# Weights of a decoder's attention stages loaded during earlier stages, and the first context tile moved to the head of the queue

**Trace summary.** One profiled execution on the slowest core, in us unless ns is written; L12 is line 12 of the kernel. 1 busy time (PEld: TensorE's weight loads), 2 busy tenths in 40 slices (PEclk: granted clock), 3 DMA queues, 4 the chain that ended last, 5 costly groups with the idle time before them and its releaser, 6 DMA issues. The chain is left out here.

```text
span 2199.8 us, 34289 instructions
## 1 busy us (share of the span) xinstructions
PE 1681.7 (76%) x12397; PEld 1496.6 (68%) x12397; DVE 1566.5 (71%) x2410; ACT 1269.9 (58%) x2420; POOL 808.8 (37%) x427
## 2 busy tenths in 40 slices
PE   5465748655669996989999988996888835999980
PEld 2355546455567775989999976775777725999970
DVE  3998989989957775447767565664877664677656
ACT  4576766856536664447888633332555515888860
POOL 2988887898710000240000153442333343000005
PEclk8786878776789998999999998997999967999995
DMA  5001000000010002035666329001000016666623
GB/s 180 29 30 39 30 29 29 30 29 29 20 39 11 10 6 85 25 103 197 213 223 217 114 87 319 0 0 40 11 11 10 1 60 239 221 211 208 221 92 107
DMA packets 91810, 195.70 MB, mean 89 GB/s; under 512 B 16848, under 2 KB 66640, under 8 KB 80016
## 3 DMA queue, kind: packets, MB, share of 16 engines
q1 hardware_dynamic: 73952, 165.86, 22.7%
q0 software_dynamic: 6144, 16.79, 2.4%
q10 hardware_dynamic: 11568, 11.14, 1.5%
HBM read 150.37 MB, written 43.38 MB: 88 GB/s over the span
## 5 line engine op out<-in xcount | busy, mean ns | idle before, releaser
L87 PE MATMUL e_u<-e_xnt_lo,e_w_hi 128*128 128x256 f32 (+1 forms) x800 | 255.6, 319 | 33.1 <-DVE e_w_lo L2209 14.6
L384 PE MATMUL m_ps_t<-ident,m_h 128*128 128x128 f32 x512 | 102.4, 366 | 214.5 <-DVE m_h L686 184.4
L88 PE MATMUL e_a<-e_w_hi,e_hid_lo 128*128 128x256 f32 x928 | 263.1, 283 | 0.0
L87 PE MATMUL e_a<-e_w_lo,e_hid_hi 128*128 128x256 f32 x928 | 263.0, 283 | 0.0
L89 PE MATMUL e_a<-e_w_hi,e_hid_hi 128*128 128x256 f32 x928 | 262.9, 283 | 0.0
L88 PE MATMUL e_u<-e_xnt_hi,e_w_lo 128*128 128x256 f32 (+1 forms) x800 | 242.6, 303 | 0.0
L89 PE MATMUL e_u<-e_xnt_hi,e_w_hi 128*128 128x256 f32 (+1 forms) x800 | 242.0, 302 | 0.0
L384 PEld LDWEIGHTS m_ps_t<-ident,m_h 128*128 128x128 f32 x512 | 81.7, 189 | 228.3 <-DVE m_h L686 197.1
L1759 DVE TENSOR_TENSOR e_hid_lo<-e_hid,e_hid_hi 128x256 fp32r<-128x256 f32 (+1 forms) x216 | 108.8, 504 | 173.8 <-ACT e_hid_hi L1575 171.6
L671 DVE RECIPROCAL m_quot<-m_quot 128x512 f32<-128x512 f32 x64 | 212.8, 3331 | 27.6 <-POOL m_quot L266 27.3
L1568 ACT ACTIVATE e_hid<-e_u,e_b 128x256 f32<-128x256 f32 (+1 forms) x216 | 116.0, 537 | 139.2 <-PE e_u L89 137.1
(11 more groups left out here) (391 smaller groups left out, 4755.8 us busy)
## 6 DMA issues: line engine op xcount, KB each, us to landing
e_raw<-in_e_W SPq DMA_DIRECT2D x90, 1024.0 KB, 4.8
m_b_all<-m_rows SPq DMA_DIRECT2D x32, 512.0 KB, 3.7
regions<-zeros SPq DMA_DIRECT2D x1, 16384.0 KB, 53.4
sorted_out<-e_block_out ACTq DMA_DIRECT2D x42, 256.0 KB, 2.2
e_block_in<-regions SPq DMA_DIRECT2D x23, 256.0 KB, 3.2
e_b<-in_e_b SPq DMA_DIRECT2D x45, 128.0 KB, 5.0
sorted_in<-zeros SPq DMA_DIRECT2D x1, 4864.0 KB, 18.3
e_block_in<-sorted_in SPq DMA_DIRECT2D x19, 256.0 KB, 5.4
```

Source lines behind the costliest of these rows:

```text
L87: nc.tensor.matmul(out, lh, rl, start=first, stop=False, skip_group_check=skip)
L88: nc.tensor.matmul(out, ll, rh, start=False, stop=False, skip_group_check=skip)
L384: last = nc.tensor.transpose(ps_t[:, b // 2, left:left + P], h[:, at, k, c, b * P:(b + 1) * P], ident[:])
```

**Starting point.**

| | us |
|---|---|
| median of three runs | 2202.71 (2199.92 to 2202.73) |
| profiled execution, its time | 2201.66 |
| profiled execution, span | 2199.8 |
| first cross attention, first DMA issue | 627.29 |
| self attention, first DMA issue | 1314.95 |
| second cross attention, first DMA issue | 1523.79 |
| median issue to landing: 256 KB weight Wo of cross attention | 3.5 |
| the same: 64 KB causal mask, the last load of the masked stage | 5.4 |
| the same: 512 KB Wq / 1024 KB Wkv of self attention | 3.5 / 6.6 |
| an issue on the SyncE queue | 0.43 |

**Computes.**

```python
x += mamba(ln(x))                                  # layer 0: state space scan
x += cross_attention(ln(x), context, x0 weights)   # 16 heads of 16
x += mixture(ln(x))                                # 2 shared experts, 4 routed, top 2
x += self_attention(ln(x), Wq, Wkv, Wo)            # layer 1: 8 heads of 64, l2-normed q, k
x += cross_attention(ln(x), context, x1 weights)   # with a causal and a padding mask
x += routed_experts(ln(x))                         # 8 experts, layer norm of the result

def cross_attention(Q, C):
    q, k, v = Q @ Wq.T + bq, C @ Wk.T + bk, C @ Wv.T + bv
    p = softmax(q @ k.T / 4 + masks)               # per head
    return (p @ v) @ Wo.T + bo
```

**Modification.** A tile `next_w` of 8 KB per partition is kept for the whole program. Self attention's Wq goes into it at the end of the mixture's loads, and the second cross attention's four weights go into it during self attention, once Wq is split. The first cross attention uses the same tile and still loads its weights at its own start. In both cross attentions the first context tile is now issued ahead of everything, and weights and small loads have separate semaphores.

```diff
+def cross_weights(core):
+    return [core.next_w[:, i * KT * DM:(i + 1) * KT * DM].rearrange("p (k d) -> p k d", k=KT) for i in range(4)]
+
+def load_cross(core, sp, w, name):
+    for t, n in zip(cross_weights(core), ("Wq", "Wk", "Wv", "Wo")):
+        sp.dma_start(t, w[f"{name}_{n}"]).then_inc(core.loaded[name], 16)
...
 def cross_attention(core, w, name, masked):
-        raw = [sb(n, [P, KT, DM]) for n in ("w_q", "w_k", "w_v", "w_o")]
+        raw = cross_weights(core)
...
-        LOADS = 9 + 2 * masked
+        SMALL = 5 + 2 * masked
+        w_loaded = core.loaded[name]
...
             def _(sp):
-                for t, n in zip(raw, ("Wq", "Wk", "Wv", "Wo")):
-                    sp.dma_start(t[:], w[f"{name}_{n}"]).then_inc(s["w_loaded"], 16)
-                sp.dma_start(b_q[:], w[f"{name}_bq"]).then_inc(s["w_loaded"], 16)
+                sp.wait_ge(s["cn_turned"], 1)
+                sp.dma_start(context[:], w["context"][:, 0:UB, :]).then_inc(s["cn_loaded"], 16)
+                if not masked:
+                    load_cross(core, sp, w, name)
+                sp.dma_start(b_q[:], w[f"{name}_bq"]).then_inc(s["small_loaded"], 16)
...
-                with sp.Fori(0, UNITS) as t:
+                with sp.Fori(1, UNITS) as t:
...
             def _(ac):
-                ac.wait_ge(s["w_loaded"], 16 * LOADS)
+                ac.wait_ge(w_loaded, 64)
                 for i, (t, (hi, lo)) in enumerate(zip(raw, split)):
                     nc.scalar.activation(hi[:], t[:], ACT.Copy).then_inc(s["w_high"], 1)
...
                 nc.scalar.preload_act_table(ACT.Exp)
+                ac.wait_ge(s["small_loaded"], 16 * SMALL)
                 ac.wait_ge(s["side_set"], 1)
...
-                    dve.wait_ge(s["w_loaded"], 16 * LOADS)
+                    dve.wait_ge(w_loaded, 64)
                     split_low(core, dve, [t[:] for t in raw], split, s["w_high"], s["w_low"])
+                    dve.wait_ge(s["small_loaded"], 16 * SMALL)
                     nc.vector.tensor_scalar(b_scaled[:], b_q[:], HD ** -0.5, None, ALU.mult).then_inc(s["side_set"], 1)
...
 def mixture(core, w, name, shared, routed):
                 load_set(SETS - 1, slice(1, 2))
+                sp.dma_start(core.next_w[:, 0:KT * 512].rearrange("p (k d) -> p k d", k=KT), w["a_Wq"]
+                             ).then_inc(core.loaded["a_Wq"], 16)
...
 def self_attention(core, w):
-                for t, n in zip(raw, ("Wq", "Wkv", "Wo")):
+                for t, n in zip(raw[1:], ("Wkv", "Wo")):
                     sp.dma_start(t[:], w[f"a_{n}"]).then_inc(s[f"{n}_loaded"], 16)
                 clear_blocks(core, sp, core.regions, core.blocks_cleared)
+                sp.wait_ge(s["w_low"], 1)
+                load_cross(core, sp, w, "x1")
...
-                    ac.wait_ge(s[f"{('Wq', 'Wkv', 'Wo')[i]}_loaded"], 16)
+                    ac.wait_ge((core.loaded["a_Wq"], s["Wkv_loaded"], s["Wo_loaded"])[i], 16)
```

More of the change, by code:

```diff
@@ L788, in ps @@
             return ctx.enter_context(nc.psum_tensor(f"{name}_{n}", [P, GT], F32))
-        raw = [sb(n, [P, KT, DM]) for n in ("w_q", "w_k", "w_v", "w_o")]
-        split = [(sb(f"hi{i}", t.shape, F32R), sb(f"lo{i}", t.shape, F32R)) for i, t in enumerate(raw)]
+        raw = cross_weights(core)
+        split = [(sb(f"hi{i}", [P, KT, DM], F32R), sb(f"lo{i}", [P, KT, DM], F32R)) for i in range(len(raw))]
         s_q, s_k, s_v, s_o = split
@@ L822, in cross_attention @@
         ps_t, ps_o, ps_h, ps_p = ps("t"), ps("o"), ps("h"), ps("p")
-        names = ("w_loaded w_high w_low side_set variance_ready scale_ready cn_loaded cn_turned cn_high "
+        names = ("small_loaded w_high w_low side_set variance_ready scale_ready cn_loaded cn_turned cn_high "
                  "cn_low k_ready k_taken v_ready v_taken xn_ready bias_added xn_turned xn_high xn_low q_ready q_scaled "
@@ L863, in _ @@
             def _(sp):
-                for t, n in zip(raw, ("Wq", "Wk", "Wv", "Wo")):
-                    sp.dma_start(t[:], w[f"{name}_{n}"]).then_inc(s["w_loaded"], 16)
-                sp.dma_start(b_q[:], w[f"{name}_bq"]).then_inc(s["w_loaded"], 16)
[L867 to L870, removed]
+                sp.wait_ge(s["cn_turned"], 1)
[3 more added lines that the diff above has]
+                sp.dma_start(b_q[:], w[f"{name}_bq"]).then_inc(s["small_loaded"], 16)
+                sp.dma_start(b_k[:], w[f"{name}_bk"]).then_inc(s["small_loaded"], 16)
+                sp.dma_start(b_v[:], w[f"{name}_bv"].partition_broadcast(P)).then_inc(s["small_loaded"], 16)
+                sp.dma_start(b_o[:], w[f"{name}_bo"].partition_broadcast(P)).then_inc(s["small_loaded"], 16)
+                sp.dma_start(side[:], w["side"]).then_inc(s["small_loaded"], 16)
                 if masked:
-                    sp.dma_start(padded[:], w["padding"].partition_broadcast(P)).then_inc(s["w_loaded"], 16)
-                    sp.dma_start(causal[:], w["causal"]).then_inc(s["w_loaded"], 16)
-                with sp.Fori(0, UNITS) as t:
+                    sp.dma_start(padded[:], w["padding"].partition_broadcast(P)).then_inc(s["small_loaded"], 16)
+                    sp.dma_start(causal[:], w["causal"]).then_inc(s["small_loaded"], 16)
+                with sp.Fori(1, UNITS) as t:
                     sp.wait_ge(s["cn_turned"], t + 1)
@@ L882, in _ @@
                 inverse_deviation(core, pool, s["variance_ready"], s["scale_ready"])
-                pool.wait_ge(s["w_loaded"], 16 * LOADS)
+                pool.wait_ge(s["small_loaded"], 16 * SMALL)
                 def front(t):
@@ L2316, in ps @@
             return ctx.enter_context(nc.psum_tensor(f"a_ps_{n}", [P, GT], F32))
-        raw = [sb("w_q", [P, KT, INNER]), sb("w_kv", [P, KT, 2 * INNER]), sb("w_o", [P, JT, DM])]
-        split = [(sb(f"hi{i}", t.shape, F32R), sb(f"lo{i}", t.shape, F32R)) for i, t in enumerate(raw)]
+        raw = [core.next_w[:, 0:KT * INNER].rearrange("p (k d) -> p k d", k=KT), sb("w_kv", [P, KT, 2 * INNER]),
+               sb("w_o", [P, JT, DM])]
+        split = [(sb(f"hi{i}", shape, F32R), sb(f"lo{i}", shape, F32R))
+                 for i, shape in enumerate(([P, KT, INNER], [P, KT, 2 * INNER], [P, JT, DM]))]
         s_q, s_kv, s_o = split
@@ L2338, in self_attention @@
         ps_s, ps_o = ([ps(f"{n}{i}") for i in range(2)] for n in "so")
-        names = ("Wq_loaded Wkv_loaded Wo_loaded w_high w_low consts_set variance_ready scale_ready xn_ready xn_turned xn_high xn_low "
+        names = ("Wkv_loaded Wo_loaded w_high w_low consts_set variance_ready scale_ready xn_ready xn_turned xn_high xn_low "
                  "q_ready k_ready v_ready q_copied k_copied v_copied squares_ready squares_summed norm_ready unit_ready "
@@ L2716, in decoder @@
         state_space(core, w)
+        core.next_w = core.keep("next_w", [P, 4 * KT * DM])
+        core.loaded = {n: core.sem(f"loaded_{n}") for n in ("x0", "a_Wq", "x1")}
         cross_attention(core, w, "x0", masked=False)
```

**After the run.** The kernel needs nearly the same time, 0.36% less.

The changed kernel takes 2193.59 us (median, 2190.67 to 2197.07) against 2202.72 us of the kernel before in the same comparison (2198.39 to 2204.32): ratio 0.9964, 95% interval 0.9952 to 0.9975, so 5.5 to 10.6 us faster. The profiled execution has a span of 2191.4 us, 8.4 us less than before.

A forecast was written before the change was run, and what follows sets the result against it. The prediction took the change to act only at three stage starts, where every engine waits for loads; gains of 1.5 + 1.7 + 6 = 9.2 us (0.4%) gave 2193.8 us, range 2189.5 to 2198.5.

The forecast's parts named there:

- 1.5 us from the first cross attention: First cross attention's start: ScalarE's splits wait for the four weights alone and start 1.6 us earlier; gain 1.5 us.
- 1.7 from self attention: Self attention's start: Wkv, at the head of the queue, lands near 1320.2 instead of 1321.96; gain 1.7 us.
- 6 from the second cross attention: Second cross attention's start: splits run during small loads, the mask lands earlier, the scaled bias comes 5 to 7 us earlier; 6 taken.
- Nothing was given back: All three stage starts: none of the gain is lost, since the moved loads run where the DMA engines have room.
- the landing of Wo: First cross attention: Wo goes out some 0.5 us later behind the context and lands 3.5 us after that, near 632.6.
- the small loads were to cost nothing: First cross attention: small loads land near 634.8 while the splits still run, so they cost nothing.
- The way to the other side: Last 660 us: less TensorE rest, clock 2% lower, costs 13 us, gives 2207 us; slower by over 0.2%: chance 0.04.

**Why the prediction was right in its sum, and where a step failed.**

The forecast was 2193.8 us (2189.5 to 2198.5), as a sum of 1.5 us from the first cross attention, 1.7 from self attention and 6 from the second cross attention. Measured: 2193.59 us against 2202.72, ratio 0.9964 (0.9952 to 0.9975). (The three terms taken from 2202.71 give 2193.5 and not 2193.8; nothing hangs on the difference.)

- **Main cause, the second cross attention.** The stage went from 242.18 to 235.40 us, 6.8 of the 8.4 us between the two profiled spans. Before, ScalarE and VectorE waited for eleven loads, four weights and seven small ones, the last of them the causal mask, 10.07 us into the stage, and only then split the weights; the scaled bias, which the first context copy needs, came at 13.66 us. Now the weights are there, the splits run while the small loads are under way, and the bias comes at 7.78 us, 5.9 us earlier; 6 was forecast, from the same wait. The splits themselves ended 7.0 us into the stage, 1.2 later than forecast, since VectorE reached them only at 4.5 us, behind its layer norm; as the mask came later still, that cost nothing. The first scores with the mask added (the first masked score) came 5.8 us earlier. With this part of the change alone the stage took 235.8 us and the kernel 4.9 us less than before (2.9 to 7.0). The stage's last 1 us beyond the start was not forecast. From 64 to 84 us into the stage the granted clock was 0.94 before and 1.00 after, in the next 20 us 0.98 and 0.95; nothing shows that the change moved these dips, so they aren't counted as its work.
- **The gain is not of one part.** With the weights loaded at the stage's own start it took 238.35 us; with the splits made to wait for the small loads again 239.10; with the context behind the small loads 239.29; three profiles with the whole part lie at 235.35 to 235.83. Each part undone alone gives back 3.0, 3.7 and 3.9 us in one profile each, together 10.5, more than the 6.8 that all bring: the three chains (weights and splits, small loads, context and its transposes) run side by side, and the last one to end sets the start. The prediction had given the whole to the early weights and their separate wait, and had left the context's place out of the sum. It does matter, in part through TensorE's clock: with the context last, TensorE's first product of the context with a weight came 1.24 us later, but the first masked score 2.95 us, with the clock at 0.50 (1.2 GHz) in the products of the context with Wv (the V products), and the stage ended 3.9 us later. So 1.24 of the 3.9 us are shown as a wait and about 1.6 as a slower clock, which no other profile has in that place; 0.9 stay open.
- **Self attention.** The forecast was that Wkv at the head of the queue lands 1.7 us earlier. It landed in 5.3 us in place of 6.6 and was issued 0.4 us sooner, the first K product came 1.7 us earlier after the stage's start, the stage took 207.16 us in place of 208.82, and 206.9 to 207.4 us in the four other kernels that kept this part (209.36 in the one that loaded Wq at the stage's start again). Nothing was given back. The Trainium skill, page "DMA: Bandwidth & Descriptors", section "Rules for kernel authors", advises to issue a DMA early and to wait on its semaphore late; the trace agrees: Wq was issued at 1230.10 us and needed 6.2 us to land, and was used at 1316.83.
- **The step that failed: the first cross attention.** It was forecast to gain 1.5 us, since ScalarE no longer waits for the side table and the small loads were to land, at no cost, while the splits still ran. It took 220.94 us against 220.71, and 220.60 and 220.68 in two other kernels with the same code there. Two terms were wrong. First, the landing of Wo, which the splits wait for: it was put at 3.5 us from issue to landing, as before; it took 4.7 us, went out 0.2 us later than put, and the first split began 0.3 us earlier (in three other profiles 0.7 to 0.8 us), not 1.6. The context ahead is one part of this: with the context put behind again the first split began at 5.5 us in place of 6.2 to 6.7. It is not all: with the context behind, Wo took 4.2 us in two kernels, against 3.4 before the change, though in one of them this stage's loads and waits stood as before and only the tile that the weights go to was another. Where these 0.8 us come from is open. Second, the small loads were to cost nothing, but the side table, the last of them, releases GpSimd's addition of a bias to the stream, and that ran beside VectorE's splits. It did so before the change too, where the first split took 1.11 us in place of the 0.69 that it takes alone; after it, with the split begun first, it took 1.76. With that addition made to wait for the splits, the four took 2.50 us in place of 3.57 and the stage 219.78 us. The bias came at 10.92 us against 10.58 before: 1.3 us of the forecast 1.6 were missing by Wo's landing and some 0.65 by the dearer collision, and the start came out 0.3 us later instead of earlier.
- **On the collision.** The Trainium skill, page "SBUF — State Buffer", section "SBUF: two separate sides", says that VectorE with two inputs in SBUF and a GpSimd operation that reads SBUF share one port pair as an exclusive lock, so that one blocks while the other runs. The trace agrees in that the two stretched each other (0.69 to 1.76 us, 1.26 to 1.62 us) and that both shrank when kept apart. By that rule the one that starts first keeps the pair. The starts of cross attention stages in which the addition started first agree: the addition took 1.27 or 1.28 us, about what it takes alone (1.26), and the splits lost 0.3 to 0.4 us. Where VectorE's split is recorded as the first to start (636.58 against 636.77) the rule alone doesn't give the times: in four kernels the splits lost 1.07 us each time, wherever the addition began in them (0.2 to 0.9 us after the first), and the addition took 1.33 to 1.62 us. The records don't say which had the pair when.
- **What stood in for the missing 1.5 us.** The stages that the change hardly touches differ between the two profiles by +1.8 (state space), -1.5 (mixture) and -0.5 us (routed experts), -0.2 in sum. The mixture took 465.6 us, 1.3 less than before, also in a kernel where nothing of it was changed. So the two spans differ by 8.4 us, of which the three touched stages give 0.2 - 1.7 - 6.8 = -8.2; that the median fell by 9.1 us, next to the forecast 9.2, is partly luck, as the interval (5.5 to 10.6 us) says.
- **The way to the other side**, a clock 2% lower in the late stages, did not come: the mean granted clock was 0.887 before and 0.889 after, and 0.85 in the routed experts in both.

**What to carry to other kernels.**

At a stage's start list every load with who needs it first, and give each chain its own semaphore: loading weights a stage early brings less than half of its worth while the split of them still waits for a mask that is loaded behind. Load what lets TensorE begin first, unless the loads behind it are the ones that end last: where the weights were there already, putting the context last made TensorE start 1.2 us later (the stage 3.9 us longer in one profile, a slower clock included); where they had to follow, having it first cost 0.5 to 0.9 us. When an earlier landing releases an operation of another engine, look at what that operation will then run beside, and which of the two will start first.

**What the runs showed that was not expected.**

- A load issued behind the clear of 16 MB held its queue: the issue of the second cross attention's Wq took 42.94 us on SyncE (the same load at the first cross attention's start 0.43), it landed 49.3 us after its issue, and the next load on the queue went out only at 1364.29 us. It cost nothing, since it was needed 200 us later, but nothing urgent should stand behind it in that queue. The timeline of the SyncE queue after the change:

```profile
1316.38 0.43 SPq L130 DMA_DIRECT2D regions<-zeros  x1
1321.31 42.94 SPq L141 DMA_DIRECT2D next_w<-in_x_Wq  x1
```

- The first load of a stage was not always the quickest: the context at the head of the queue had landed, and its transposes started, 3.9 us after its issue in the first cross attention (629.30 to 633.20; 3.1 to 3.4 us in three other kernels), where Wq in the same place took 2.7 before. Why was not tried.
- With the context put last in the second cross attention, TensorE paused for 1.76 us before the V products, and its clock, 1.00 through the pause, fell to 0.50 within them; in the six other profiles the pause in that place was 0.82 to 1.32 us and the clock did not fall. The longer pause came of a faster start: the clock rose 2.9 us after the first product in place of 3.6, so the products before the pause ended sooner, while VectorE was still at the mask. Which other differences had a share in the fall is open.
